# Low parts of the weight scales in eleven pieces, and an earlier third cap, in a two-layer adaLN/FFN kernel

### Which function is being tuned?

```python
def _bi_wkv(r, k, v, w, u, time_emb):          # both layers; k = v = fside
    tf = sigmoid(sum(time_emb, -1))[:, None, None]
    decay = exp(-exp(w))[None, :] * (0.5 + 0.5 * tf[:, :, 0])
    ek = exp(minimum(k, 30.0)); ekv = ek * v
    (nf, df), (nb, db) = forward and reverse scans over time: a = a*decay + ekv, b = b*decay + ek
    euk = exp(minimum(u + k, 30.0))
    base = sigmoid(r) * ((nf + nb - ekv + euk*v) / maximum(df + db - ek + euk, 1e-8))
    return base * (0.8 + 0.2 * tf)

def _L0_ffn_ref(x, ...):                        # x (4, 512, 512), inner size 1408
    w_gu   = _dequant_fp4(gate_up_packed, gate_up_scales, 128)   # 4-bit code * fp16 scale of its group
    w_down = _dequant_fp4(down_packed, down_scales, 128)
    gate, up = split(x @ w_gu.T)
    y = (silu(gate) * up) @ w_down.T
    return y / sqrt(mean(y*y, -1) + 1e-6)

x = x + _L0_ffn_ref(_L0_cond_ref(x, fside, fside, ...), ...)
x = x + _L1_ffn_ref(_L1_cond_ref(x, fside, fside, ...), ...)   # routed splines, not touched by the change
```

### What was edited?

The two GpSimd instructions for the low scale parts become eleven. A piece is made just ahead of the low product that needs it for items 0 to 4, down pieces are placed behind items 1 and 2, and four pieces (gate/up items 5 to 7 and 8 to 10, and the last two down items) stand together behind low product 4. ScalarE waits for all eleven before it writes `h_hi` for the first time. VectorE's cap for mixing step 2 moves from behind the down codes to ahead of them.

```diff
+        A = PAIRS
+        LOW_PARTS = ((0,), (1,), (A, A + 1), (2,), (A + 2, A + 3), (3,), (4,), (5, 6, 7), (8, 9, 10), (A + 4,), (A + 5,))
...
+            def low_part(i, n=1):
+                _, (high, scales, cols), _ = unpack[i]
+                cols = slice(cols.start, unpack[i + n - 1][1][2].stop)
+                raised = (gs_h if i < PAIRS else ds_h)[:, cols]
+                g.wait_ge(s["scales_high"], 1 if i < PAIRS else 2)
+                g.tensor_tensor(scales[:, cols], raised, high[:, cols], ALU.subtract).then_inc(s["scales_low"], 1)
+
             def low_product(i):
                 _, (_, scales, _), (_, lo) = unpack[i]
                 g.wait_ge(s["weights_high"], i + 1)
-                g.wait_ge(s["scales_low"], 1 if i < PAIRS else 2)
+                g.wait_ge(s["scales_low"], 1 + [i in tiles for tiles in LOW_PARTS].index(True))
                 g.tensor_tensor(lo, value(i), factor(i, scales), ALU.mult).then_inc(s["weights_low"], 1)
 
             exponentials(0)
-            g.wait_ge(s["scales_high"], 1)
-            g.tensor_tensor(gu_b, gs_h, gu_a, ALU.subtract).then_inc(s["scales_low"], 1)
             for k in range(1, 7):
                 slot(k)
                 if k >= 2:
+                    low_part(k - 2)
                     low_product(k - 2)
-                if k == 2:
-                    g.wait_ge(s["scales_high"], 2)
-                    g.tensor_tensor(dn_b, ds_h, dn_a, ALU.subtract).then_inc(s["scales_low"], 1)
+                if k == 3:
+                    low_part(PAIRS)
+                if k == 4:
+                    low_part(PAIRS + 2)
+                if k == 6:
+                    low_part(5, 3)
+                    low_part(8, 3)
+                    low_part(PAIRS + 4)
+                    low_part(PAIRS + 5)
                 if k == 3:
                     slope_signs()
...
                     a.wait_ge(s["hidden_ready"], e + 1)
+                    if e == 0:
+                        a.wait_ge(s["scales_low"], len(LOW_PARTS))
                     a.activation(h_hi[:, j, :], Tg[:, j % 2, :], ACT.Copy).then_inc(s["hidden_high"], 1)
...
             scans(1)
+            exponentials(2)
             down_codes()
             for k in range(2, 7):
-                if fresh[k]:
+                if fresh[k] and k > 2:
                     exponentials(shares[k])
```

### What did one profiled run look like?

How to read it: one execution, slowest core, us unless ns; L and a number is a source line. 1 busy time by engine, 2 the same in 40 slices (tenths; PEclk the granted TensorE clock), 3 DMA queues, 4 the chain that set the end, 5 groups by cost and what they waited for, 6 DMA issues and landing times.

```text
span 629.3 us, 5734 instructions
## 1 busy us (share of the span) xinstructions
PE 402.3 (64%) x1731; PEld 175.9 (28%) x1731; DVE 505.9 (80%) x737; ACT 308.8 (49%) x590; POOL 345.0 (55%) x280
## 2 busy tenths in 40 slices
PE   0000055756968696787888967878889999994200
PEld 0000012322423243333333423333334445441100
DVE  3799999998999886996988859969888685125886
ACT  2663554446734664355546743445467433346104
POOL 2658688667766662643656626436556431245237
PEclk9999998877978988887889978878899999998555
DMA  7400001100005010000000100000002100000004
GB/s 261 167 17 17 17 34 28 57 17 0 18 1 218 17 67 1 18 1 17 17 1 17 68 1 17 1 17 1 1 0 74 67 0 1 1 33 1 0 1 103
DMA packets 12783, 21.88 MB, mean 35 GB/s; under 512 B 2960, under 2 KB 3152, under 8 KB 12752
## 3 DMA queue, kind: packets, MB, share of 16 engines
q1 hardware_dynamic: 11312, 21.48, 9.6%
q0 software_dynamic: 1440, 0.04, 0.7%
HBM read 17.28 MB, written 4.24 MB: 34 GB/s over the span
## 4 chain that ended last, share of the span: by engine, by line
DVE 47%; PE 26%; issue 15%; ACT 5%; POOL 3%; DMA 2%; SPq 1%; POOLq 0%; DVEq 0%; ACTq 0%
DVE F L930 11%; DVE G L937 9%; PE ps L760 6%; PE ps L761 6%; PE ps L762 6%; DVE ps L954 3%; DVE F L946 3%; PE ps L847 2%; PE ps L848 2%; PE ps L849 2%; POOL out L509 2%; DVE Tg L1173 2%; DVE xs L1120 2%; DMA xTb<-in_xT 2%; DVE ps L982 2%
## 5 line engine op out<-in xcount | busy, mean ns | idle before, releaser
L760 PE MATMUL ps<-base_hi,wg_hi 128*128 128x512 f16 x352 | 148.0, 420 | 96.6 <-DVE Tg L1173 74.5
L761 PE MATMUL ps<-base_lo,wg_hi 128*128 128x512 f16 x352 | 146.8, 417 | 0.0
L762 PE MATMUL ps<-base_hi,wg_lo 128*128 128x512 f16 x352 | 145.9, 415 | 0.0
L488 POOL TENSOR_TENSOR h_lo<-Tg,h_hi 128x512 f16<-128x512 f32 x44 | 52.6, 1196 | 139.8 <-ACT h_hi L713 139.6
L760 PEld LDWEIGHTS ps<-base_hi,wg_hi 128*128 128x128 f16 x352 | 37.0, 105 | 154.1 <-DVE Tg L1173 84.0
L937 DVE TENSOR_TENSOR_SCAN G<-ps,F 128x512 f32<-128x512 f32 x64 | 78.9, 1274 | 1.1
L847 PE MATMUL ps<-wd_hi,h_hi 128*128 128x512 f16 x176 | 68.7, 390 | 14.7 <-DVE xf L1082 12.6
L713 ACT ACTIVATE h_hi<-Tg 128x512 f16<-128x512 f32 x44 | 27.6, 628 | 87.4 <-DVE Tg L1177 87.4
L848 PE MATMUL ps<-wd_lo,h_hi 128*128 128x512 bf16 x176 | 68.6, 390 | 0.0
L849 PE MATMUL ps<-wd_hi,h_lo 128*128 128x512 f16 x176 | 68.3, 388 | 0.0
L762 PEld LDWEIGHTS ps<-base_hi,wg_lo 128*128 128x128 bf16 x352 | 37.3, 106 | 50.8 <-issue 16.3
(11 more groups left out here) (165 smaller groups left out, 840.2 us busy)
## 6 DMA issues: line engine op xcount, KB each, us to landing
kbuf<-in_kT SPq DMA_DIRECT2D x20, 256.0 KB, 3.0
xTb<-in_xT SPq DMA_DIRECT2D x4, 1024.0 KB, 6.0
z<-in_x SPq DMA_DIRECT2D x4, 1024.0 KB, 9.5
out<-z SPq DMA_DIRECT2D x16, 256.0 KB, 2.7
h_lo<-in_gu_pack SPq DMA_DIRECT2D x1, 704.0 KB, 6.6
xf<-in_gu_scale SPq DMA_DIRECT2D x1, 704.0 KB, 7.8
z<-in_dn_pack SPq DMA_DIRECT2D x1, 640.0 KB, 11.9
h_hi<-in_dn_scale SPq DMA_DIRECT2D x1, 640.0 KB, 12.7
```

The costliest lines, as they stand in the source:

```text
L488: g.tensor_tensor(h_lo[:, j, :], Tg[:, j % 2, :], h_hi[:, j, :], ALU.subtract).then_inc(s["hidden_low"], 1)
L760: nc.tensor.matmul(dst, wg_hi[:, m, cols], base_hi[:, m, :], start=(m == 0), stop=False)
L761: nc.tensor.matmul(dst, wg_hi[:, m, cols], base_lo[:, m, :], start=False, stop=False)
L762: return nc.tensor.matmul(dst, wg_lo[:, m, cols], base_hi[:, m, :], start=False, stop=(m == CT - 1))
```

### How fast was the old version?

| | |
|---|---|
| median of 3 runs | 632.58 us (631.15 to 633.32) |
| the profiled execution | 631.02 us, its span 629.3 us |
| VectorE (DVE) busy | 505.9 us, 80% |
| TensorE (PE) busy | 402.3 us, 64% |
| GpSimd (POOL) busy | 345.0 us, 55% |
| ScalarE (ACT) busy | 308.8 us, 49% |
| chain that ended last, by engine | DVE 47%; PE 26%; issue 15%; ACT 5%; POOL 3%; DMA 2% |

### Faster or slower?

The kernel now needs 0.88% more time.

The changed kernel took 638.09 us (median of 5 runs, 637.15 to 638.89), the kernel before 633.32 us beside it (also a median of 5); the ratio is 1.0088, with a 95% interval of 1.0068 to 1.0109. The change made the kernel slower by about 5 us. The profiled execution took 637.15 us, with a span of 635.4 us.

A forecast was written before the change was run, and what follows sets the result against it. VectorE was taken to set the end of the stretch between 16 and 112 us. 8.7 us removed, 6.5 added by the four pieces and 3.3 by meetings: about 1 us more, 633.6 us, range 630.0 to 637.5.

The forecast's parts named there:

- what the smaller pieces give back at the start: VectorE in steps 1 and 2: about 3.3 us of wait and 5 us of mask and product were to go.
- the wait before the scan of step 1: VectorE stood 3.38 us while the 5.53 us difference held back `ekv`; about 3.3 us of that was to go.
- the mask of item 1 and the product behind it: VectorE's 4.97 us mask and 1.63 us product beside GpSimd's 5.02 us difference: 5 us were to come off.
- the bunch of four: Four pieces behind low product 4: about 6.2 us on GpSimd, ending near 104.5, delaying first `h_hi` and VectorE by 6.5 us.
- the meetings of the two engines: Pieces, slope signs and earlier `ekv` meeting masks and caps of steps 2 to 6: 1 to 5 us more, likeliest 3.3.
- the earlier cap: VectorE's cap for mixing step 2, moved ahead of the down codes: claimed to save some 0.4 us of waiting.

### Why was the prediction wrong?

The main cause of the measured loss is where four of the eleven pieces stand: together behind low product 4, in front of ScalarE's first write of `h_hi` and of GpSimd's own next work. GpSimd worked on them from 96.56 to 103.78 us, ScalarE's copy came at 103.88 instead of 98.08, and VectorE stood 4.78 us. With those four moved to places where GpSimd waits anyway, and nothing else changed, the kernel took 632.2 us, 5.9 us less than the changed kernel and 0.24% less than the kernel before (interval 0.13 to 0.35%), where the changed kernel took 0.88% more. A second cause adds 3.0 us in the trace: a piece of 512 columns stands right ahead of the slope signs and the next `ekv`, and VectorE's product of item 2 took 3.92 us instead of 0.69. With the two 512-column pieces moved and the four left, the kernel took 633.9 us. With both groups moved it took 628.4 us, 0.8% less than before. With the four alone moved, only the timed runs show a gain over the kernel before, as the first scan of step 7 comes at 107.34 us in the trace against 106.21; with both groups moved trace and times agree, 3.1 us ahead at that scan and 5.7 us in the medians.

Point by point:

- **Right: what the smaller pieces give back at the start.** The forecast was 3.3 us for the wait before the scan of step 1; the scans behind it started 3.3 us earlier, once the 0.34 us by which that whole trace runs early is taken off. For the mask of item 1 and the product behind it the forecast was 5 us; the way from the own value of step 2 to its denominator fell from 7.2 to 1.7 us, by 5.5.
- **Nearly right in size: the bunch of four.** Forecast were 6.2 us of work, an end near 104.5 us and a cost of 6.5, by way of ScalarE's wait. The pieces took 7.2 us and ended at 103.78; the near hit of the end is partly luck, since they took 1.0 us longer but began some 1.7 us earlier than forecast. The interval from scan 6 to scan 7 grew by 7.1 us, and 6.3 of them came back when the four were moved; the other 0.8 is the cap of step 7, which still took 2.00 us then (1.19 before). What the forecast did not see is a second path beside ScalarE's wait. With that wait taken away by other memory for the raised down scales, the timed median fell by only 2.8 us and the trace's path by 1.8: `h_lo`, two low products and `ekv` of step 7 stand behind the pieces in GpSimd's order, and VectorE's next scan needs that `ekv`.
- **Wrong, the step that failed: the meetings of the two engines.** The forecast gave them 3.3 us, 1 to 5 at most. By the traces they cost about 8.3: 1.0 on the down codes, 0.9 on the product of item 0, 0.8 on each of the caps of steps 3, 4 and 6, 0.5 on a new wait for ScalarE's square in step 3, 3.2 on the product of item 2, and 0.4 in step 5, less 0.2 by which a wait for ScalarE in step 4 grew shorter. Of these, moving the two 512-column pieces shows the 3.0 around the product of item 2, and the kernel before with the earlier cap alone has the first two as well (3.69 us for 2.60, 1.63 for 0.69), so those come with the cap; the others are read off the two traces. The rule in the forecast was that a meeting costs up to the rest of one GpSimd instruction. It can cost several: that product waited through the end of the slope signs, the `ekv` and the numerator's sum, which followed one another without a gap. With the 512-column piece elsewhere, the product took 0.69 us.
- **Not settled: the earlier cap.** The forecast was that it saves 0.4 us of waiting. In the changed kernel's trace 0.5 us of wait ahead of that square's next use is indeed gone, but the down codes and the product of item 0 took 1.0 and 0.9 us longer. Alone the cap made a ratio of 0.9997 (0.9979 to 1.0015), while its trace shows VectorE 1.5 us later at step 2, since `ekv` of step 2 then falls beside the down codes and the numerator's sum beside the product of item 0. The profiled execution of the kernel before was one of its quicker ones, so the two can't be reconciled closer than that.

Put in the measured sizes (wait before the scan, earlier cap, mask and product of item 1, meetings, interval of the bunch), the sum is -3.3 - 0.5 - 5.5 + 8.3 + 7.1, or +6.1 us, as much as the two profiled spans differ; the timed medians differ by 4.8. The forecast of 633.6 us had each gain near its size, and 5 us too little on the meetings.

That a GpSimd instruction and certain VectorE instructions exclude each other is what the Trainium skill's page "SBUF — State Buffer", section "Who interferes with whom", states: a `tensor_scalar` in a two-port mode contends with GpSimd for a port pair that they share, an instruction with two SBUF inputs contends through the shared read side with a GpSimd instruction that reads SBUF, and the loser "fully blocks". The traces agree with the blocking, for the mask (4.97 us beside a GpSimd instruction of 5.02), the fp32 cap from `kbuf` to `E` (2.01 us where it took 0.42 alone) and the product of two SBUF tiles; no trace here shows the ports themselves. The product of item 2 shows more than a wait for the one instruction in flight: it began at 58.42 us and was still held while two GpSimd instructions that began later, at 59.31 and 60.54, ran through.

### What carries over to other kernels?

Cutting a long instruction of a side engine frees those behind it only if the pieces go where that engine waits anyway; the same eleven pieces gave 638.2 us in one order and 628.4 us in another. Before placing one, look in the side engine's timeline for its idle time and for what its queue holds next, and ask which instruction of the other engine will run at that moment that the traces show to be held by it. Count a meeting as up to the whole run of gapless instructions, not as the rest of the one in flight.

### What the hardware did that was not expected

VectorE's product of two 16-bit SBUF tiles, 0.69 us alone, was held for 3.92 us across the ends of two GpSimd instructions (59.34 and 60.57 us) and done only when GpSimd had a gap at 61.79; with one more piece at the end of that run it took 5.03 us. In the same kernel a mask at 97.41, beside two pieces of 1.81 us with no gap between them, took 1.26 us and ended at 98.67, shortly after their boundary at 98.37, and the product behind it 2.00 us, while the next piece, of 1,024 columns, took 2.56 us instead of 2.12. The lines of both engines:

```profile
96.56 3.60 POOL L431 TENSOR_TENSOR xf<-xf,h_hi 128x768 bf16<-128x768 f16 x2
97.41 1.26 DVE L922 TENSOR_SCALAR wg_lo<-wg_lo 128x1024 uint16<-128x1024 uint16 x1
98.70 2.00 DVE L925 TENSOR_TENSOR wg_hi<-wg_lo,h_hi 128x1024 f16<-128x1024 f16 x1
100.12 2.56 POOL L431 TENSOR_TENSOR z<-h_hi,z 128x1024 bf16<-128x1024 f16 x1
```

So at such a boundary sometimes the one and sometimes the other engine goes first; what decides it, no run here shows.

Pieces are also dearer by the column than the whole: 5.53 us for 2816 columns is 1.96 ns each, 0.67 us for 256 columns is 2.6, and 1.81 us for 768 is 2.4.
